# Two transformer layers with experts: the second experts' rows are weighted on chip and scatter-added to sums in DRAM

## The edit

The second experts' outputs no longer go to DRAM in tile order to be gathered again. The second route stores each token's two weights and two expert numbers behind its row in `tokens1` (rows of 260 values in place of 256), so that a gathered row brings them along. For each tile VectorE picks the weight whose expert number is the tile's, ScalarE multiplies the tile by it, and GpSimd scatter-adds the tile's rows to `sums` in DRAM, one scatter at a time; rows that hold nobody go to 128 rows behind the last token's. The second cross-attention stores X to `sums` beforehand. GpSimd issues the gather of tile t+4 ahead of the scatter of tile t. `finish` is two DMAs, each of half of `sums`, DRAM to DRAM.

In both routes the first gathers (one tile of four in the first, two tiles in the second) are issued at the end of the route's block, before its barrier. In the first experts the low parts of expert 0's weights, which GpSimd made in the route, are made by VectorE at the start of the experts' block.

```diff
@@ two_layers @@
+ROW = D + 4
-        keep.tokens1, keep.outs1 = dram("tokens1", (S * B, D)), dram("outs1", (TILES1 * TILE1, D))
+        keep.tokens1, keep.sums = dram("tokens1", (S * B, ROW)), dram("sums", (S * B + P, D))
@@ gathers, issued in the routes and in the experts @@
+def gather_first(pool, keep, t):
+    for m in range(SUB0):
+        at = SUB0 * t + m
+        pool.indirect_dma_start(
+            keep.xs0[0:ROWS0, t % 2, m, :], None, keep.tokens0,
+            bass.IndirectOffsetOnAxis(ap=keep.source[0:ROWS0, at:at + 1], axis=0),
+            bounds_check=S * B - 1, oob_is_err=True).then_inc(keep.ld_xs0[t % 2], 16)
+def gather_second(pool, keep, t):
+    pool.indirect_dma_start(
+        keep.xs1[:, t % 2, :], None, keep.tokens1,
+        bass.IndirectOffsetOnAxis(ap=keep.source[:, t:t + 1], axis=0),
+        bounds_check=S * B - 1, oob_is_err=True).then_inc(keep.ld_xs1[t % 2], 16)
@@ route, gpsimd @@
-            if not second:
-                for k in range(FC):
-                    c = f0_piece(k)
-                    pool.wait_ge(a_hi, k + 1)
-                    pool.tensor_tensor(w_lo[:, 0, c], raw[:, 0, c], w_hi[:, 0, c].bitcast(F32),
-                                       ALU.subtract).then_inc(g_lo, 1)
+            if second:
+                pool.wait_ge(st_tail, 16)
+            pool.wait_ge(d_step, steps["source"])
+            if second:
+                for t in range(2):
+                    gather_second(pool, keep, t)
+            else:
+                gather_first(pool, keep, 0)
@@ route, sync (second) @@
+                sp.wait_ge(d_step, steps["weights"])
+                sp.dma_start(keep.tokens1.rearrange("(s b) d -> b s d", b=B)[:, :, D:ROW],
+                             tail[0:B, :, :]).then_inc(st_tail, 16)
+                sp.wait_ge(st_tail, 16)
@@ first_experts @@
+            gather_first(pool, keep, 1)
+            first_low()
+            for t in range(1, TILES):
+                low(Batch(t % 2, t // 2))
+                if t + 1 < TILES:
+                    pool.wait_ge(s_xT, reuse(t + 1))
+                    gather_first(pool, keep, t + 1)
...
+            for k in range(FC):
+                dve.tensor_tensor(w_lo[:, 0, piece(k)], raw[:, 0, piece(k)], w_hi[:, 0, piece(k)].bitcast(F32),
+                                  ALU.subtract).then_inc(d_w, 1)
@@ second_experts, sync @@
-            pipeline(sp, [(hidden_bias, 3), (store, 0), (output_bias, 2)], TILES1)
+            pipeline(sp, [(hidden_bias, 3), (output_bias, 2)], TILES1)
@@ second_experts, gpsimd @@
+            def gather(t):
+                pool.wait_ge(s_xT, reuse(t))
+                pool.wait_ge(d_share, reuse(t))
+                gather_second(pool, keep, t)
+            for t in range(2, 4):
+                gather(t)
             for t in range(TILES1):
+                if t + 4 < TILES1:
+                    gather(t + 4)
+                pool.wait_ge(a_y, done(t))
+                if t > 0:
+                    pool.wait_ge(st_y[(t - 1) % 2], 16 * ((t - 1) // 2 + 1))
+                    pool.sem_inc(g_y, 1)
+                pool.indirect_dma_start(
+                    keep.sums, bass.IndirectOffsetOnAxis(ap=keep.target[:, t:t + 1], axis=0), ys[:, t % 2, :], None,
+                    bounds_check=keep.sums.shape[0] - 1, oob_is_err=True,
+                    compute_op=ALU.add).then_inc(st_y[t % 2], 16)
@@ second_experts, scalar @@
+            def out(b):
+                act.wait_ge(d_y, done(b.s))
+                act.wait_ge(d_share, done(b.s))
+                act.wait_ge(g_y, reuse(b.s))
+                act.activation(ys[:, b.u, :], yb[:, b.u, :], ACT.Identity,
+                               scale=share[:, column(b)]).then_inc(a_y, 1)
+            pipeline(act, [(gelu(0), 1), (gelu(1), 1), (out, 0), (high(0), 1), (high(1), 1)], TILES1)
@@ second_experts, vector @@
+            def share_of(b):
+                dve.wait_ge(ld_x[b.u], b.loaded)
+                dve.scalar_tensor_tensor(out=picked[:, :], in0=xs[:, b.u, D + 2:ROW], scalar=keep.te[:, column(b)],
+                                         in1=xs[:, b.u, D:D + 2], op0=ALU.is_equal, op1=ALU.mult,
+                                         accum_out=share[:, column(b)]).then_inc(d_share, 1)
@@ second_cross_attention, sync @@
+            def store_x(b):
+                sp.wait_ge(d_x3, done(b.s))
+                sp.dma_start(keep.sums[0:S * B, :].rearrange("(s b) d -> s b d", b=B)[b.s],
+                             X[0:B, b.s, :]).then_inc(st_x3, 16)
@@ finish @@
-        (32 indirect gathers on gpsimd, 32 scalar_tensor_tensor on vector, 16 stores on sync)
+            sp.dma_start(out[0:HALF, :], keep.sums[0:HALF, :]).then_inc(stored, 16)
+            act.dma_start(out[HALF:2 * HALF, :], keep.sums[HALF:2 * HALF, :]).then_inc(stored, 16)
```

More of the change, by code:

```diff
@@ L882, in route @@
         diff, ex, den, rden = sb("diff", [P, S, E]), sb("ex", [P, S, E]), sb("den", [P, S]), sb("rden", [P, S])
-        idx = sb("idx", [P, 2, S])
+        tail = sb("tail", [P, S, ROW - D])
+        weights, chosen = tail[:, :, 0:2], tail[:, :, 2:4]
+        lost = sb("lost", [P, TILES1])
+        st_tail = sem("st_tail")
         hot = sb("hot", [P, 2, S, E])
@@ L979, in _ @@
             if second:
-                link(dve.tensor_tensor(full[A], by8(run[at][A, PAD + S - 1, :], [B, E, FULL1]),
-                                       keep.view("thresholds")[A].unsqueeze(1).to_broadcast([B, E, FULL1]), ALU.is_gt))
-                link(dve.tensor_reduce(upto[0][A, PADE:PADE + E], full[A], AX.X, ALU.add))
+                link(dve.tensor_tensor(full[:], by8(run[at][:, PAD + S - 1, :], [P, E, FULL1]),
+                                       keep.view("thresholds").unsqueeze(1).to_broadcast([P, E, FULL1]), ALU.is_gt))
+                link(dve.tensor_reduce(upto[0][:, PADE:PADE + E], full[:], AX.X, ALU.add))
                 au, step = 0, 1
                 while step < E:
-                    link(dve.tensor_tensor(upto[1 - au][A, PADE:PADE + E], upto[au][A, PADE:PADE + E],
-                                           upto[au][A, PADE - step:PADE + E - step], ALU.add))
+                    link(dve.tensor_tensor(upto[1 - au][:, PADE:PADE + E], upto[au][:, PADE:PADE + E],
+                                           upto[au][:, PADE - step:PADE + E - step], ALU.add))
                     au, step = 1 - au, 2 * step
-                link(dve.tensor_scalar(base[A], upto[au][A, PADE - 1:PADE + E - 1], float(TILE1), None, ALU.mult))
+                link(dve.tensor_scalar(base[:], upto[au][:, PADE - 1:PADE + E - 1], float(TILE1), None, ALU.mult))
                 link(dve.tensor_tensor(rank[A], rank[A], base[A].unsqueeze(1).to_broadcast([B, S, E]), ALU.add))
[L992 to L996, removed]
+                link(dve.tensor_tensor(below[:], upto[au][:, PADE:PADE + E].unsqueeze(1).to_broadcast([P, TILES1, E]),
+                                       by8(keep.view("fills")[:, 0:TILES1], [P, TILES1, E]), ALU.is_le))
+                link(dve.tensor_reduce(te[:], below[:], AX.X, ALU.add))
             for j in range(2):
@@ L1016, in _ @@
                 link(dve.tensor_tensor(steep[A], steep[A], gone[A], ALU.add))
-                link(dve.scalar_tensor_tensor(out=tile[A], in0=idx[A], scalar=float(SUB0), in1=steep[A],
+                link(dve.scalar_tensor_tensor(out=tile[A], in0=chosen[A].rearrange("p s j -> p j s"), scalar=float(SUB0), in1=steep[A],
                                               op0=ALU.mult, op1=ALU.add))
@@ L1034, in _ @@
             dve.wait_ge(s_who, 1)
-            link(dve.tensor_scalar(keep.source[0:ROWS, 0:SUBS], ps_who[0:ROWS, 0:SUBS], -1.0, 0.0,
-                                   ALU.add, ALU.max))
+            who = ps_who[0:ROWS, 0:SUBS]
+            link(dve.tensor_scalar(keep.source[0:ROWS, 0:SUBS], who, -1.0, 0.0, ALU.add, ALU.max), "source")
+            if second:
+                link(dve.scalar_tensor_tensor(out=lost[:, :], in0=who, scalar=0.0,
+                                              in1=keep.view("nobody").to_broadcast([P, TILES1]),
+                                              op0=ALU.is_equal, op1=ALU.mult))
+                link(dve.scalar_tensor_tensor(out=keep.target[:, :], in0=who, scalar=-1.0, in1=lost[:, :],
+                                              op0=ALU.add, op1=ALU.add))
+        @block.gpsimd
+        def _(pool):
+            pool.memset(ones[:, :], 1.0).then_inc(g_ones, 1)
+            for k in range(2):
+                pool.memset(run[k][:, 0:PAD, :], 0.0).then_inc(g_ones, 1)
+                pool.memset(upto[k][:, 0:PADE], 0.0).then_inc(g_ones, 1)
+            if second:
+                pool.wait_ge(st_tail, 16)
+            pool.wait_ge(d_step, steps["source"])
+            if second:
+                for t in range(2):
+                    gather_second(pool, keep, t)
+            else:
+                gather_first(pool, keep, 0)
         @block.sync
@@ L1045, in _ @@
```

(91 more changed lines are left out.)

85 lines of the change are left out of this document (31 added, 54 removed).

## The program it belongs to

```python
def _L1_ffn_ref(x, rW1, rb1, rW2, rb2, We1, be1, We2, be2):
    rh = gelu(x @ rW1 + rb1)
    router_probs = softmax(rh @ rW2 + rb2)
    expert_weights, expert_indices = top_k(router_probs, 2)
    ...
    for e in range(4):
        xi = x * token_mask[..., e:e + 1]
        h = gelu(xi @ We1[e] + be1[e])          # 256 -> 1024
        yo = h @ We2[e] + be2[e]                # 1024 -> 256
        out = out + yo * combine_w[..., e:e + 1]
    return out

x = x + first_cross_attention(layernorm(x), ctx_1024)
x = x + self_attention_and_8_experts(layernorm(x))
x = x + second_cross_attention(layernorm(x), ctx_1024, mask)
x = x + _L1_ffn_ref(layernorm(x), ...)
```

## The kernel as it stood

| | us |
|---|---|
| median of 3 runs | 976.02 (973.41 to 977.45) |
| the profiled execution, own time | 978.2 |
| the profiled execution, span of the trace | 976.4 |
| PE busy in the span | 763.8 (78%) |
| DVE busy | 563.3 (58%) |
| POOL busy | 407.8 (42%) |
| ACT busy | 330.6 (34%) |

### Profiler output for the unedited kernel

How to read it: one execution, slowest core, us unless ns; L and a number is a source line. 1 busy time by engine, 2 the same in 40 slices (tenths; PEclk the granted TensorE clock), 3 DMA queues, 4 the chain that set the end, 5 groups by cost and what they waited for, 6 DMA issues and landing times. The chain is left out here.

```text
span 976.4 us, 18187 instructions
## 1 busy us (share of the span) xinstructions
PE 763.8 (78%) x4868; PEld 627.8 (64%) x4869; DVE 563.3 (58%) x1483; ACT 330.6 (34%) x812; POOL 407.8 (42%) x499
## 2 busy tenths in 40 slices
PE   5899996399853399999993688869449999999700
PEld 4688885134542299999993466746428999999600
DVE  0599993396659166766661466723655555555333
ACT  1355552143422144444430233336203333333200
POOL 4244431352534677777531577516211111111076
PEclk9599997555755599999997799978659999999955
DMA  6233320700132524444003456735114443444133
GB/s 190 73 99 100 110 85 9 45 0 1 42 128 102 150 72 147 139 136 138 26 28 101 138 171 202 206 114 210 58 64 119 139 145 120 148 140 125 55 102 101
DMA packets 72147, 104.39 MB, mean 107 GB/s; under 512 B 22989, under 2 KB 56174, under 8 KB 71086
## 3 DMA queue, kind: packets, MB, share of 16 engines
q1 hardware_dynamic: 60954, 87.94, 29.0%
q0 software_dynamic: 9536, 14.38, 6.6%
q10 hardware_dynamic: 1620, 1.64, 0.6%
HBM read 90.38 MB, written 13.50 MB: 106 GB/s over the span
## 5 line engine op out<-in xcount | busy, mean ns | idle before, releaser
L1170 POOL TENSOR_TENSOR f_lo<-f_raw,f_hi 128x512 fp32r<-128x512 f32 x56 | 89.6, 1609 | 39.4 <-ACT f_hi L1196 39.3
L1393 POOL DMA_INDIRECT f_xs<-tokens,source x28 | 28.4, 1014 | 170.0 <-PE f_ps_x L1482 144.7
L1240 DVE CAST f_h_hi<-f_g 128x500 fp32r<-128x500 f32 x64 | 39.3, 614 | 61.4 <-ACT f_g L1212 61.1
L1307 PE MATMUL f_ps_y<-f_lo,f_h_hi 128*125 128x256 f32 x256 | 72.1, 282 | 0.0
L1307 PE MATMUL f_ps_y<-f_hi,f_h_hi 128*125 128x256 f32 x256 | 72.0, 281 | 0.0
L1307 PE MATMUL f_ps_y<-f_hi,f_h_lo 128*125 128x256 f32 x256 | 71.8, 281 | 0.0
L1212 ACT ACTIVATE f_g<-f_ps_h 128x500 f32<-128x500 f32 x64 | 37.6, 589 | 98.3 <-PE f_ps_h L1289 98.2
L1519 PE MATMUL f_ps_y<-w_hi,f_h_hi 128*128 x224 | 65.5, 293 | 1.2 <-DVE f_h_lo L1448 1.2
L1519 PE MATMUL f_ps_y<-w_hi,f_h_lo 128*128 x224 | 63.4, 283 | 0.0
L1519 PE MATMUL f_ps_y<-w_lo,f_h_hi 128*128 x224 | 63.3, 283 | 0.0
L1407 ACT ACTIVATE f_g<-f_u 128x512 f32<-128x512 f32 x56 | 35.4, 632 | 72.8 <-DVE f_u L1432 72.8
(11 more groups left out here) (266 smaller groups left out, 2184.7 us busy)
## 6 DMA issues: line engine op xcount, KB each, us to landing
f_raw<-in_w_f SPq DMA_DIRECT2D x8, 2048.0 KB, 9.4
f_b<-in_be SPq DMA_DIRECT2D x28, 512.0 KB
f_raw<-in_w_f SPq DMA_DIRECT2D x16, 512.0 KB, 5.7
ctxT<-in_ctxT SPq DMA_DIRECT2D x16, 361.0 KB, 3.0
e_ctxT<-in_ctxT SPq DMA_DIRECT2D x16, 361.0 KB, 4.6
ctxN<-in_ctx SPq DMA_DIRECT2D x16, 256.0 KB, 2.8
e_ctxN<-in_ctx SPq DMA_DIRECT2D x16, 256.0 KB
outs<-f_ys SPq DMA_DIRECT2D x8, 500.0 KB
```

What stands on the lines that cost most here:

```text
L1170: pool.tensor_tensor(w_lo[:, b.u, c], raw[:, b.u, c], w_hi[:, b.u, c].bitcast(F32), ALU.subtract).then_inc(g_w, 1)
L1240: dve.tensor_copy(h_hi[:, f % RING, :], g[:, f % 2, :]).then_inc(d_hh, 1)
L1307: mm = pe.matmul(ps_y[b.u][0:R, m * D:(m + 1) * D], l, r, start=(f == 0 and k == 0 and m % 2 == 0), stop=(f == FC - 1 and k == 2), skip_gr ...
```

## Timing with the edit

Run time went down by 4.1%.

| | before | after |
|---|---|---|
| median, us | 976.74 (973.41 to 983.75, 4 runs) | 936.86 (936.67 to 939.44, 4 runs) |
| ratio, with its 95% interval | | 0.9589 (0.9534 to 0.9644) |
| span of the profiled execution | 976.4 | 934.9 |

The account below looks back on a forecast made before the run. PE bounds the second experts' tiles (185 of 187 us), and 53.6 us behind the last tile overlap with nothing. The sum was 976 - 36 - 2.5 + 1 = 938.5 us, range 929 to 953.

Parts of the forecast that it names:

- The main cause: Behind the last tile: removing the gather, weigh and store chain leaves 17.5 us for 53.6, 36 gained.
- The strongest way to the other side: Second experts' tiles: scatters wait for landings; at 8.3 us each, 28 tiles lose 45 us, ending at 983; slower 0.09.
- The four terms inside the end: Behind the last tile: ScalarE's weighting, one scatter, the barrier and the copy, 17.5 us together.
- ScalarE's weighting: Behind the last tile: ScalarE's weighting takes about 0.9 us with the delay of the last split of h.
- The scatter to its landing: Behind the last tile: one scatter takes 1.1 us of issue and some 4 us to land.
- The end of the block and the barrier: Between the last scatter and the copy: 1.5 us for the barrier.
- The copy of 1.6 MB to the end of the kernel: Finish: DRAM to DRAM copy takes 9 to 10 us, and half a microsecond for the end.
- a net gain of 1.5 us: Ahead of the end: 2.5 us gained by earlier first gathers in both routes, 1 us lost to stores.
- the extra stores: Stores of X and the tails of token rows: perhaps 1 us lost.
- The earlier gathers: Ends of both routes: first gathers start 1.7 us earlier in the second, likewise in the first; 2.5 us gained together.

## Review

### Why the prediction was right, and where its terms were off

The main cause stands as forecast. The last bias addition ended at 922.8 of 976.4 us before and at 916.2 of 934.9 after: 53.6 us behind the last tile have become 18.7, which is 34.9 of the 41.5 us between the spans. The forecast had 36 (17.5 left), and 938.5 us in all against 936.9 measured. What went away is the issue of 32 gathers by GpSimd, one every 1.39 us, 44.5 us with nothing beside them; with 16 of them left out of the old kernel, its end shrank by 21.4 us, 1.34 each.

The strongest way to the other side was the chain of scatters, each waiting for the landing of the one before, with slower tiles if one took over 6.7 us. The chain exists: with each tile scattered twice the tiles took 271.7 us in place of 192.6, and the scatters started every 4.6 us, or 5.4 in the mean where a gather stood between two. With one scatter it hides under a tile of 6.69 us, and the tiles took 192.6 us against 192.9 before. The forecast's 4 to 5 us was nearly the right size; the room left is 1.3 us by the longer cycle. The Trainium skill, "DMA: Bandwidth & Descriptors", section "Rules for kernel authors", says that an accumulating DMA reads its destination and writes it later with nothing holding the bytes in between, so that the earlier one's semaphore has to be waited for; no run here left that wait out, and it cost nothing here, since GpSimd waited for ScalarE's rows before each scatter.

The four terms inside the end were all off and nearly cancelled, which is luck. ScalarE's weighting and the way to the scatter: 0.9 us forecast, 1.5 measured. The scatter to its landing: 5.1 forecast, 3.8 measured, since the landing is counted from the start of the issue and the forecast added the issue to it. The end of the block and the barrier: 1.5 forecast, 5.4 measured; with the copy moved into the experts' own block it was issued 5.4 us sooner behind the scatter, and the end was 5.3 us shorter. At the ends of the routes 1.5 us is indeed what passes between the landing of the last gather and the next block, so what takes the other 3.9 us here stays open. The copy of 1.6 MB to the end of the kernel: 10 forecast, 7.9 measured. Sum: 17.5 forecast, 18.7 measured.

Ahead of the end the forecast had a net gain of 1.5 us, made of 2.5 from issuing the first gathers before the routes' barriers less 1 for the extra stores. That step failed in its parts. The earlier gathers brought nothing. In the second route the forecast had them 1.7 us earlier, right behind the list of which token stands in which row; they were issued 1.1 us behind the start of the operation that writes it, where it was 1.9, so 0.8 us earlier. And the next block did not begin until 1.5 us after the last of them had landed (719.71 and 721.22 us), where the barrier before had no gather to wait for: from the list to the experts' first product it took 9.0 us after and 8.7 before. In the first stage (the first route and the first experts) that stretch took 19.3 us after and 17.7 before, because the first tile's rows now wait for the 4.9 us that VectorE spends on expert 0's low parts.

Two effects were not foreseen at all. Without GpSimd's subtractions beside it the first route's vector chain takes 24.7 us and not 32.1, since operations on 100x32 values fall from 1.19 to 0.18 us. And the first experts' tiles take 190.8 us and not 186.3, since their gathers are issued one tile ahead where it was two; with that order alone put back they took 186.3 again and PE's waits of 2.9 us for gathered rows were gone. The diff shows this plainly (the gather of tile t+1 behind the low parts of tile t, where t+2 stood) and the forecast passed over it. Together the first stage gave 1.3 us between the two traces. With the whole first stage put back the kernel took 940.3 us, 0.9620 of before, and its end was 19.4 us, so the gain does not depend on it. That the forecast's total came within 2 us of the measured one is thus in part luck: its main term was right to 1.2 us by errors that cancel, and 5.5 us of the difference between the two spans lie where the code is the same.

### What to carry to other kernels

Where indirect gathers stand behind a pipeline with nothing beside them, count them times the pace of their issue (1.39 us here), not their bytes; turning them into one scatter for each tile, issued beside a TensorE stage that is full, hides them as long as one scatter's cycle, from its issue to the issue that follows its landing, is shorter than a tile. The block that ends in such a scatter should issue what comes next itself: the block's end and barrier behind the last scatter (5.4 us) were dearer than the scatter (3.8). A gather issued ahead of a barrier gains little if the block's end waits for its landing, as the traces here suggest. In a diff that moves many things, look at the index of each prefetch and at what computes beside a chain of short vector operations; both moved more here than the "first gathers earlier" that was argued for.

### What the runs showed of the hardware that was not expected

- VectorE operations on 100x32 values take 0.18 us alone and 1.18 to 1.19 us while GpSimd runs subtractions of 128x512, 1.24 us each, one behind the other; eight of them cost the first route 7.4 us. The Trainium skill, "SBUF — State Buffer", section "SBUF: two separate sides", says that VectorE and GpSimd share one port pair as an exclusive lock, held for a whole instruction, which on VectorE's side concerns operations in a two-port mode or with two SBUF inputs. The trace agrees: each short operation ends about 0.05 us behind one of GpSimd's subtractions, and at 306.45 us, right behind GpSimd's last, the lengths are those of the kernel without it. It also shows that not every operation is caught. With the first stage put back, a product of two 100x128 tiles took 1.29 us beside a subtraction, and the reduction of one tile right behind it its usual 0.29 while the next subtraction ran:

```profile
296.63 1.29 DVE L1008 TENSOR_TENSOR r_mine<-r_hot,r_rank 100x128 f32<-100x128 f32 x1
297.96 0.29 DVE L1009 TENSOR_REDUCE r_slot<-r_mine 100x16 f32<-100x128 f32 x1
```

- An adding scatter of 128 rows of 1 KB costs GpSimd 1.54 to 1.64 us of issue and lands 3.8 us (median) behind its start; a plain one 0.98 to 1.04 and 2.5.
- The end of a block comes behind the landing of GpSimd's gathers, though the program has no wait for them there. At all 11 ends of routes with gathers just issued, in six kernels, the next block's first operation stands 1.4 to 1.5 us behind the landing of the last gather, whether that lands 2.9 us behind the end of its issue (314.37, 317.32, then 318.77 us in the changed first route) or 2.0 (717.68, 719.71, then 721.22 in its second). Without gathers in flight, in the kernel before, the next block's first operation stands 1.2 and 1.6 us behind VectorE's last (316.74 to 317.95 and 721.09 to 722.73). No run tested this by itself. Behind the landing of the last scatter it was 5.4 us to the copy's issue, 3.9 more than that; whether GpSimd's own end or the start of the copy takes them was not separated.
